# Another order of the calls in a two-block transformer kernel on eight cores

### What does this kernel compute?

```python
def _L0_xattn_ref(hidden_states, memory, W_mem, W_gate, b_gate, norm_w):
    memory_proj = jnp.einsum('bme,de->bmd', memory, W_mem)
    scores = jnp.einsum('bnd,bmd->bnm', hidden_states, memory_proj) / jnp.sqrt(jnp.float32(D))
    attn = jax.nn.softmax(scores, axis=-1)
    memory_context = jnp.einsum('bnm,bmd->bnd', attn, memory_proj)
    gate_input = jnp.concatenate([hidden_states, memory_context], axis=-1)
    gate = jax.nn.sigmoid(jnp.einsum('bnf,df->bnd', gate_input, W_gate) + b_gate)
    fused = hidden_states + gate * memory_context
    return _rmsnorm(fused, norm_w)

def _L1_xattn_ref(...):
    x = rms_norm(hidden_states, ln_in_w)
    mixed = jnp.where(vm, x @ v_qkv, x @ l_qkv)
    ...
    q, k = apply_rotary(q, k, position_ids, l)
    ctx = sdpa(q, k, v, causal=True)
    attn_out = jnp.where(vm, ctx @ v_dense, ctx @ l_dense)
    hidden_states = residual + attn_out
    ci = rms_norm(hidden_states, ln_post_cross_w)
    ...
    hidden_states = hidden_states + cctx @ cdense_w
    mi = rms_norm(hidden_states, ln_post_attn_w)
    v_out = jax.nn.silu(mi @ v_gate) * (mi @ v_up) @ v_down
    l_out = jax.nn.silu(mi @ l_gate) * (mi @ l_up) @ l_down
    return hidden_states + jnp.where(vm, v_out, l_out)
```

### What does the change do?

Only the order of the calls in each engine's list and of the loads on the queue is changed. Every call is there as often as before, and each keeps its waits (`first_warm` is the old wait and 12 products under a name). The core of the diff, parts that repeat the same kind of move left out:

```diff
             sp.dma_start(cx[:, :], a["cx"]).then_inc(cx_in, 16)
+            sp.dma_start(w_l0[:, 0:KD * D + D], a["w_gate_m"]).then_inc(gate_m_in, 16)
+            load_chunk(0)
             sp.dma_start(b_row[:, :], a["b_gate"]).then_inc(b_in, 16)
-            sp.dma_start(w_l0[:, 0:KD * D + D], a["w_gate_m"]).then_inc(gate_m_in, 16)
+            sp.dma_start(xn[:, :], a["xn"]).then_inc(xn_in, 16)
             load_chunk(1)
-            load_chunk(0)
-            sp.dma_start(xn[:, :], a["xn"]).then_inc(xn_in, 16)
             load_chunk(2)
...
+            load_chunk(7)
+            load_chunk(6)
             load_chunk(5)
-            load_chunk(6)
+            load_chunk(9)
             load_chunk(8)
-            load_chunk(7)
-            load_chunk(9)
+            load_chunk(12)
             load_chunk(10)
+            load_chunk(14)
             load_chunk(13)
             load_chunk(11)
-            load_chunk(14)
-            load_chunk(12)
...
             act.preload_act_table(ACT.Exp)
-            mask_tables()
             q0_out()
             bias_high()
             exp0()
+            mask_tables()
+            diagonals(0)
+            p0_t_out()
             gm_out()
-            p0_t_out()
-            split_chunk(1)
             am_out(0)
-            diagonals(0)
             trig_out()
             am_out(1)
             gate(0)
             diagonals(1)
             gate(1)
+            split_chunk(1)
             split_chunk(2)
-            squares_f(0)
             split_ft(0)
             split_ft(1)
+            squares_f(0)
...
+            values_out(0)
+            split_chunk(7)
             split_chunk(4)
+            q_out(0)
...
             idle_zeros()
+            positions()
             fixed_columns()
-            ones_in_blocks()
-            positions()
+            bias_low()
             softmax0_and_picks()
-            bias_low()
             split_hi(0)
-            split_lo(1)
             split_lo(0)
             fuse(0)
             fuse(1)
+            weigh(0)
+            split_lo(1)
             split_lo(2)
...
             queries_t(0)
-            qkv_values(1)
             mask(0)
             scores(0)
+            qkv_values(1)
+            less_top(0, 0, 0)
+            queries_t(1)
+            less_top(0, 0, 1)
+            keys_t(1)
             mask(1)
...
             less_top(0, 1, 0)
             less_top(0, 1, 1)
+            cross_input_t(1)
             probs_t(0, 1, 0)
-            cross_input_t(1)
             probs_t(0, 1, 1)
```

More of the change, by code:

```diff
@@ L473, in _ @@
             gate(1)
+            split_chunk(1)
             split_chunk(2)
-            squares_f(0)
             split_ft(0)
             split_ft(1)
+            squares_f(0)
             squares_g(0)
             squares_f(1)
+            trig_scale(0)
+            squares_g(1)
+            trig_scale(1)
+            values_out(0)
+            split_chunk(7)
             split_chunk(4)
-            squares_g(1)
-            trig_scale(0)
+            q_out(0)
             residual(0)
             split_chunk(5)
-            values_out(0)
-            trig_scale(1)
             fill_vblk(0)
-            q_out(0)
-            split_chunk(6)
-            split_chunk(8)
             values_out(1)
-            q_out(1)
             probs(0, 0, 0)
             probs(0, 0, 1)
+            q_out(1)
             probs_t_out(0, 0, 0)
-            residual(1)
             probs_t_out(0, 0, 1)
             fill_vblk(1)
+            residual(1)
+            split_chunk(6)
             probs(1, 0, 0)
+            ctx_t_out(0)
             probs(1, 0, 1)
-            ctx_t_out(0)
+            probs_t_out(1, 0, 0)
             ck_blocks()
-            probs_t_out(1, 0, 0)
-            split_chunk(10)
             probs_t_out(1, 0, 1)
@@ L507, in _ @@
             x2_t_out(0)
-            split_chunk(9)
+            split_chunk(8)
             cq_out(0)
             ctx_t_out(1)
-            split_chunk(13)
             probs(0, 1, 0)
             probs(0, 1, 1)
+            x2_t_out(1)
             probs_t_out(0, 1, 0)
-            x2_t_out(1)
+            squares_x2(1)
+            cq_out(1)
             probs_t_out(0, 1, 1)
[L517 to L520, removed]
             probs(1, 1, 0)
             probs(1, 1, 1)
-            squares_x3(0)
+            cctx_t_out(0)
             probs_t_out(1, 1, 0)
             probs_t_out(1, 1, 1)
+            squares_x3(0)
             mi_high(0)
+            cctx_t_out(1)
+            mi_high_out(0)
+            split_chunk(9)
+            squares_x3(1)
+            split_chunk(12)
+            mi_high(1)
+            tanh_part(0, 0)
+            split_chunk(10)
             split_chunk(14)
-            mi_high_out(0)
-            cctx_t_out(1)
+            tanh_part(0, 1)
+            split_chunk(13)
+            mi_high_out(1)
             split_chunk(11)
[L531 to L534, removed]
+            tanh_part(0, 2)
             split_h(0, 0)
-            mi_high_out(1)
-            tanh_part(0, 2)
-            split_chunk(12)
             split_h(0, 1)
@@ L543, in _ @@
             split_h(1, 0)
+            split_h(1, 1)
             tanh_part(1, 2)
-            split_h(1, 1)
             split_h(1, 2)
@@ L769, in _ @@
             fuse(1)
+            weigh(0)
+            split_lo(1)
             split_lo(2)
             split_hi(3)
-            weigh(0)
-            weigh(1)
             split_lo(3)
             split_ft(0)
+            weigh(1)
             split_ft(1)
@@ L784, in _ @@
             k_out(1)
+            ones_in_blocks()
             highest(1, 0, 0)
@@ L788, in _ @@
             ctx_t_low(0)
+            add_dense(0)
             cv_blocks()
-            add_dense(0)
             context(1, 0)
@@ L795, in _ @@
             add_dense(1)
-            context(0, 1)
             highest(1, 1, 0)
             highest(1, 1, 1)
+            context(0, 1)
             add_cross(0)
             x3_weigh(0)
+            context(1, 1)
             mi_low(0)
-            context(1, 1)
-            mi_low_out(0)
             add_cross(1)
             x3_weigh(1)
+            mi_low_out(0)
+            mi_low(1)
             mlp(0, 0)
-            mi_low(1)
+            mlp(0, 1)
             mi_low_out(1)
-            mlp(0, 1)
             h_low(0, 0)
@@ L812, in _ @@
             h_low(0, 1)
-            h_low(0, 2)
             mlp(1, 0)
             mlp(1, 1)
+            h_low(0, 2)
+            mlp(1, 2)
             h_low(1, 0)
-            mlp(1, 2)
             h_low(1, 1)
+            result(0)
             h_low(1, 2)
-            result(0)
             result(1)
@@ L860, in cross_q_weights @@
                 last.then_inc(cq_w_r, 1)
+            qkv_scales()
             zero_blocks()
-            qkv_scales()
+            root_both(0)
+            root_both(1)
             root(0, 0)
-            root_both(0)
             root(0, 1)
+            split_lo(4)
             cross_q_weights()
-            root_both(1)
+            split_lo(6)
+            root(2, 0)
+            split_lo(8)
             split_lo(5)
[L870 to L876, removed]
             root(2, 1)
@@ L879, in _ @@
             root(3, 0)
-            split_lo(14)
-            split_lo(11)
+            split_lo(9)
             root(3, 1)
             split_lo(12)
+            split_lo(10)
+            split_lo(11)
+            split_lo(13)
+            split_lo(14)
         @block.tensor
@@ L894, in product, with first_warm @@
                 return mm(o, ll, rh, False, stop)
+            def first_warm(n):
+                pe.wait_ge(idle_set, 1)
+                keep_warm(n, H(0))
             def keep_warm(n, bank):
@@ L1224, in down @@
                     units(G(t), slice(D, E * D), range(FULL), None, FULL - 1).then_inc(down_mm, 1)
[L1226 to L1229, removed]
+            first_warm(12)
             warm_start()
@@ L1233, in _ @@
             warm_start()
+            gate_x(1, 0)
+            gate_x(0, 0)
             warm_start()
             warm_start()
-            gate_x(1, 0)
-            gate_x(0, 0)
+            warm_start()
             scores0()
+            warm_start()
+            gate_x(0, 1)
             gate_x(1, 1)
-            gate_x(0, 1)
             gm_product()
             probs0_t()
+            gate_bias(1)
             gate_bias(0)
             attend0()
-            gate_bias(1)
             trig_product()
             context_gate(0)
+            warm_gate()
             context_gate(1)
             warm_gate()
+            fused_t(0)
             warm_gate()
             warm_gate()
+            fused_t(1)
             warm_gate()
             warm_gate()
-            warm_gate()
-            fused_t(0)
-            fused_t(1)
             qkv_high(0, 0)
@@ L1265, in _ @@
             queries_t(0)
-            qkv_values(1)
             mask(0)
             scores(0)
+            qkv_values(1)
```

(41 more changed lines are left out.)

### What did one profiled run look like?

The page is one execution under the profiler, slowest core; times in us unless marked ns, Lnnn a source line. Parts: engine busy times, 40 slices in busy tenths (PEclk is TensorE's granted clock), DMA queues, the critical chain, the costliest instruction groups (busy, mean ns, idle before and its releaser), DMA issues.

```text
span 84.4 us, 1599 instructions; the slowest of 8 cores (83.1 to 84.4 us)
## 1 busy us (share of the span) xinstructions
PE 77.4 (92%) x610; PEld 62.0 (73%) x610; DVE 42.9 (51%) x117; ACT 45.7 (54%) x111; POOL 30.5 (36%) x31
## 2 busy tenths in 40 slices
PE   4989999599999999999997979999999999999970
PEld 4957865488889677977576757888898679866860
DVE  1104725999698856374482284805485145401520
ACT  6005276589977887899729779834437303201000
POOL 7000000054999995000895186655203700000000
PEclk9999999999999999999999999999999999999999
DMA  1998999889692091950012000700000000000101
GB/s 17 242 189 244 303 311 315 287 265 363 149 320 120 16 312 31 283 87 0 0 53 79 0 0 0 248 8 0 0 0 0 0 0 0 0 8 0 49 13 62
DMA packets 3321, 9.24 MB, mean 109 GB/s; under 512 B 369, under 2 KB 626, under 8 KB 3314
## 3 DMA queue, kind: packets, MB, share of 16 engines
q1 hardware_dynamic: 3314, 9.14, 36.5%
HBM read 8.87 MB, written 0.26 MB: 108 GB/s over the span
## 4 chain that ended last, share of the span: by engine, by line
PE 70%; DMA 12%; DVE 7%; ACT 3%; SPq 3%; issue 2%; DVEq 0%
PE ps L888 62%; DMA stage<-in_w_qkv 12%; PE ps L1095 4%; ACT sm L409 2%; DVE qkv_lo L559 2%; DVE top L677 2%; PE ps L1190 1%; PE ps L1121 1%; PE ps L1139 1%; DVE qkv_hi L553 1%; DVE inv L685 1%; DVE ctx_n L689 1%; ACT sm L291 1%; DVE y L565 1%; DVE f L565 1%
## 5 line engine op out<-in xcount | busy, mean ns | idle before, releaser
L829 POOL TENSOR_TENSOR gu_lo<-stage,gu_hi 128x1024 fp32r<-128x1024 f32 (+1 forms) x6 | 12.8, 2146 | 0.8 <-ACT gu_hi L291 0.8
L833 POOL TENSOR_TENSOR rms<-mean_sq,minus_half 128x1 f32<-128x1 f32 x6 | 3.8, 639 | 21.1 <-ACT sm L306 10.1
L829 POOL TENSOR_TENSOR down_lo<-stage,down_hi 128x512 fp32r<-128x512 f32 (+1 forms) x4 | 7.3, 1830 | 7.4 <-ACT down_hi L291 7.4
L888 PE MATMUL ps<-gu_hi,t_hi 128*128 128x512 f32 (+1 forms) x24 | 9.5, 395 | 0.0
L888 PE MATMUL ps<-gu_lo,t_hi 128*128 128x512 f32 (+1 forms) x24 | 8.9, 371 | 0.0
L888 PE MATMUL ps<-idle 128*128 128x256 f32 x31 | 7.6, 384 | 1.2 <-DVE idle L568 1.2
L888 PEld LDWEIGHTS ps<-idle 128*128 128x128 f32 x31 | 5.9, 260 | 2.3 <-DVE idle L568 1.2
L452 ACT ACTIVATE h<-ps 128x256 f32<-128x256 f32 (+1 forms) x6 | 2.2, 363 | 9.5 <-PE ps L888 9.5
L888 PE MATMUL ps<-gu_hi,t_lo 128*128 128x512 f32 (+1 forms) x24 | 6.0, 371 | 0.0
L888 PE MATMUL ps<-down_hi,h_hi 128*128 128x256 f32 (+3 forms) x18 | 6.0, 352 | 0.0
L562 DVE TENSOR_TENSOR h_lo<-ps,h_hi 128x256 fp32r<-128x256 f32 x6 | 2.5, 421 | 6.7 <-ACT h_hi L291 6.7
(11 more groups left out here) (171 smaller groups left out, 179.4 us busy)
## 6 DMA issues: line engine op xcount, KB each, us to landing
stage<-in_w_gu SPq DMA_DIRECT2D x4, 512.0 KB, 5.8
stage<-in_w_qkv SPq DMA_DIRECT2D x4, 384.0 KB, 10.9
stage<-in_w_down SPq DMA_DIRECT2D x2, 512.0 KB, 4.4
stage<-in_w_gu SPq DMA_DIRECT2D x2, 352.0 KB, 4.0
stage<-in_w_dense SPq DMA_DIRECT2D x1, 512.0 KB, 12.8
w_late<-in_w_late SPq DMA_DIRECT2D x1, 512.0 KB, 13.0
gxf<-in_gxf SPq DMA_DIRECT2D x1, 409.0 KB, 6.2
xw<-in_xw SPq DMA_DIRECT2D x1, 384.0 KB, 4.4
```

The costliest lines, as they stand in the source:

```text
L829: pool.tensor_tensor(lo, stage[0:rows, n % RING, 0:cols], f32(hi), ALU.subtract).then_inc(w_lo_r[n % RING], 1)
L833: pool.tensor_tensor(rms[:, n, t:t + 1], mean_sq[:, n, t:t + 1], minus_half[:, :], ALU.pow).then_inc(rms_r[n], 1)
L888: return pe.matmul(o, lhs, rhs, start=start, stop=stop, skip_group_check=True)
```

### What were the times without the change?

| | us |
|---|---|
| time, median of 2 runs (85.88 and 87.35) | 86.61 |
| profiled execution: its own time | 86.22 |
| profiled execution: span of the slowest core (others 83.1 to 83.7) | 84.4 |
| TensorE busy in the span | 77.4 (92%) |
| ScalarE busy | 45.7 (54%) |
| VectorE busy | 42.9 (51%) |
| GpSimd busy | 30.5 (36%) |
| granted TensorE clock, all cores | 1.0 |

### What happened to the run time?

Slower: a run takes 8.1% more time than it did.

The changed kernel takes 94.27 us, the median of 11 runs (92.47 to 95.81). The kernel before took 86.37 us beside it (10 runs). The ratio is 1.0805, with a 95% interval of 1.0738 to 1.0871: the change is 8% slower.

A forecast was written before the change was run, and what follows sets the result against it. Loads were taken to bound the kernel until about 17 us, TensorE after that. A t_hi copy 1.5 us later, plus 0.3 us exposed, less 0.8 us won in the middle, gave +1.0 us: 87.6 us, range 85.1 to 89.3.

The forecast's parts named there:

- the late bias: At the start: gate bias lands near 12.2 us, first softmax's exponential starts near 13.6 us and not 9.58.
- the slack: Before the first t_hi copy: waits of ScalarE and VectorE for chunks absorb most of 4 us, leaving 1.5 us.
- the gain in the middle: TensorE, 40 to 50 us: transposes fill waits, winning 0.8 us of at most 1 us.
- The rival: At the start: bias not held up, t_hi 0.6 us sooner; with 0.8 us from the middle, 85.2 us; no separate chance.

### Why was the prediction wrong?

**The main cause.** The load of the gate bias, 1 KB, was put behind two loads of 384 KB, and landed at 10.94 us. Its split (into a high and a low half) stands ahead of the first softmax on ScalarE and, by the change, on VectorE, so TensorE waited 2.6 us for the softmax, and the clock granted to it then fell to 0.50 from 14 to 20 us. With this load alone moved back, the kernel took 89.96 us and not 94.27 (1.0464 of the kernel before and not 1.0805). With the new order of the five early loads alone, in the otherwise unchanged kernel before, it took 89.79 us, 1.0462 of it. No other move that was tried is worth as much.

**Right in kind: the late bias.** The prediction said that the bias would land with the first weight chunk, near 12.2 us, and hold up the exponential of the first softmax until 13.6 us. It landed at 10.94 us, and the exponential started at 12.38 us, 2.8 us late and not 4. The Trainium skill, "DMA: Bandwidth & Descriptors", section "Queues, rings and completion order", states that each DMA engine takes a queue's descriptors in ring order; by that rule the small load is taken up only behind the large ones, and the trace agrees: it landed 7.90 us after its issue.

**Wrong: the slack.** The step that failed is that most of the 4 us would fall into slack and delay the first t_hi copy (the high half of the input of the qkv products, with which the long busy stretch begins) by only 1.5 us. It came 4.4 us later on the slowest core (17.84 to 22.27 us), more than the exponential's own 2.8 us. Two things were wrong in it.

The first is the size of the slack. With 22 products of zeros put into TensorE's wait, the clock held at 1.00 and the exponential was still late, by 2.9 us in the median of the eight cores; the t_hi copy was late by 2.3 us. So about 0.6 us fell into slack and not 2.5. The trace of the kernel before has 1.2 us on its slowest core: ScalarE's first gate result was done at 14.52 us, and VectorE took it up at 15.75 us.

The second is the clock, which was nowhere in the sum. The prediction walked on with the durations of the old rows, and those were taken at full clock. The two products with the context for one tile took 2.04 us, where four of them had taken 1.98 us. In the change the exponential was late by 3.3 us in the median of the cores and the t_hi copy by 4.6 us; with the wait filled it was late by 2.3 us, and the kernel took 91.17 us (1.0634), about 1.7 points of the ratio less. The warm products of zeros in the kernel were a hint: they keep TensorE busy through known waits, and a new wait has none.

**Wrong: the gain in the middle.** The prediction counted on 0.8 us won behind the gate, where transposes fill waits, and on 0.3 us lost where the scores now come right behind the queries. The loss there was 1.9 us on the slowest core and 0.2 to 1.8 us on the others, as ScalarE waited for a weight chunk whose slot came free late before it copied the queries; the clock fell behind it on two of the eight cores, to 0.57 on the slowest. With the bias early and everything behind the gate put back, the kernel took 87.37 us and not 89.96 (1.0207 and 1.0464 of the kernel before), so the new order there costs 2.6 points, some 2.2 us, instead of winning 0.8 us. It is not one misplaced call: copying the queries ahead of the splits of the chunks brought no gain (93.61 us, 1.0904, with 94.27 us and 1.0805 in the change), and the old treatment of the chunks with the bias early brought none (91.10 us, with 89.96 us); in both, TensorE waited 1.3 us for ScalarE's copy of the values instead. Which calls make up the 2.6 points stays open. Candidates in the traces, none tested by itself, are waits of TensorE of 0.7 and 0.4 us on every core that the kernel before does not have.

**Not seen: the start by itself.** Even with the early bias and the old order behind the gate, 1.8 us remain (87.37 and 85.59 us). The traces suggest two reasons, neither tested by itself. From the fused product to the first qkv product it takes 2.3 us on most cores where it took 1.7, as ScalarE now splits chunks 1 and 2 right ahead of t_hi; and VectorE's position table is slowed, as told below.

**Not seen: the slowest of eight.** The time is that of the slowest core, and a fall of the clock can hit single cores. With the bias load moved back, the typical core needed about 85.4 us of span and the slowest 87.5 to 89.6 us; in the kernel before these were 83.4 and at most 84.4 us. So about half of what remained there came from single cores. In three of the four executions the slowest was one whose clock fell (means of 0.943 to 0.981); in the fourth it kept a mean of 1.00 at 87.5 us, so the clock is not all of it. How near the others were shows in one execution: on two of its cores TensorE was busy for 3.33 of the 4 us from 10 to 14 us, and from 14 to 18 us the clock of one was 1.00 and that of the other 0.62.

**The rival** of the prediction, a small load not held up by the large ones and 85.2 us, did not occur.

### What carries over to other kernels?

Before a load is moved back, see which list holds its first reader, and what stands behind that reader: the place of a 1 KB load in the queue was worth 3.4 points of this kernel's ratio. A new wait of 2 to 3 us on TensorE is to be priced twice, once as the wait and once as a possible stretch at half clock behind it, and the durations in that stretch are to be taken at that clock. When the time is that of the slowest of several cores, look at how near each core is to such a wait, not only at one core's chain.

### What did the runs show of the hardware?

A small VectorE operation on a 64x64 table became five times as long when a memset of GpSimd ran beside it. In the kernel before that memset was over by 1.75 us; in the change it stands behind an operation that reads the load of gxf. Timeline of the changed kernel, VectorE and then GpSimd, and last VectorE's line in the kernel before:

```profile
7.32 1.04 DVE L619 TENSOR_SCALAR pos_neg<-pos_f 64x64 f32<-64x64 f32 x1
...
7.32 1.00 POOL L848 MEMSET vblk<- 128x1088 f32 x1
...
7.58 0.19 DVE L619 TENSOR_SCALAR pos_neg<-pos_f 64x64 f32<-64x64 f32 x1
```

It took 0.19 us before, with no memset beside it. The two started together and ended together, as if the VectorE operation had waited for the memset. In the same way mi_lo took 2.02 us in the change beside a 2.40 us split of GpSimd, and 0.48 us elsewhere. Not every VectorE operation is slowed so: in the kernel before, one that reads a 128x256 tile and PSUM took its usual 0.42 us at 23.38 us, within a 2.40 us split of GpSimd. The Trainium skill, "GPSIMD Engine Reference", section "1. Specifications", says that GpSimd shares its SBUF interfaces with VectorE, with contention for VectorE operations in a two-port mode or with two inputs in SBUF. The trace agrees for mi_lo, which has two such inputs; in which mode the 64x64 operation ran, no trace here shows. What it costs in the kernel's time was not measured.

Products that compute nothing saved time: 22 of them took the ratio from 1.0805 to 1.0634, by keeping the clock at 1.00 behind a wait.
